# Where the row maxima of an attention are computed, and three of four chunks handed over inside it

## What was changed

The steps of the units are computed anew: each unit has an estimated VectorE time (0.115 us and 2 x its keys / 960), and all units are laid out at the smallest even rates of that time per step with which every group's maxima are done 4 steps ahead of its start. In the full attentions all units are equal, and the formula gives the steps that they had.

After the last unit, steps without units remain at the end of an attention. In eleven of them a handover now does, for chunks 0 to 2, what the next stages did: turn the contexts (`keep`), project them and add the residual (`out`), statistics and norm, and turn the normed tokens (`turn`). The last chunk follows at the start of the next stage. This holds for the causal attention into the full one, and for both full attentions into their experts; `project_out` remains after the linear attention alone. The load of the experts' first weights (2 MB) is started in the attention's end instead of at the experts' start. The attention has 24 more semaphores, and the experts 4 more.

```diff
-    units, at = [], []
+    units, made = [], [0.0]
     for i, (b, g) in enumerate(groups):
-        first = len(units)
 ...
-        n = len(units) - first
-        at += [start[i] - keys[b] - GAP + k * keys[b] // n for k in range(n)]
-    for k in range(len(units) - 1, 0, -1):
-        at[k - 1] = min(at[k - 1], at[k])
-    begin = at[0]
+        made += [made[-1] + 0.115 + 2 * u[4] / 960 for u in shapes]
+
+    due = [(start[i] - GAP, made[max(k for k, u in enumerate(units) if u[0] == i) + 1]) for i in range(len(groups))]
+    begin = -keys[0] - GAP
+    at, corner = [], (begin, 0.0)
+    while len(at) < len(units):
+        rate, to = max(((w - corner[1]) / (t - corner[0]), (t, w)) for t, w in due if t > corner[0])
+        while len(at) < len(units) and made[len(at) + 1] <= to[1] + 1e-9:
+            at.append(min(to[0] - 1, math.floor(corner[0] + (made[len(at)] - corner[1]) / rate + 1e-6)))
+        corner = to
+    for k in range(len(units) - 1, -1, -1):
+        at[k] = min([at[k], start[units[k][0]] - GAP - 1] + at[k + 1:k + 2])
+    tail = at[-1] + 1
...
+    hand = {}
+    for k, op in enumerate((("keep", 0), ("out", 0), ("keep", 1), ("out", 1), ("turn", 0), ("keep", 2), ("out", 2), ("turn", 1), None, None,
+                            ("turn", 2))):
+        hand[tail + 1 + k] = op or ("", 0)
...
+    class Handover:
+        def pe_keep(self, pe, k, c):
+            if k:
+                pe.wait_ge(self.s["te"], k)
+            for i in range(CT):
+                ins = pe.transpose(bank(self.banks[0])[:, P * i:P * i + P], XH[:, (CT * c + i) * P:(CT * c + i + 1) * P], IDF[:, :])
+            ins.then_inc(self.s["t"], 1)
+        def act_keep(self, act, k):
+            act.wait_ge(self.s["t"], k + 1)
...
+            act.copy(self.kept[k % 2], bank(self.banks[0])).then_inc(self.s["te"], 1)
+        def pe_out(self, pe, k):
+            pe.wait_ge(self.s["te"], k + 1)
...
+            for i in range(CT):
+                ins = pe.matmul(bank(self.banks[1])[:, P * i:P * i + P], self.kept[k % 2][:, P * i:P * i + P], self.W, start=True, stop=True)
+            ins.then_inc(self.s["o"], 1)
+        def dve_out(self, dve, k, c):
+            dve.wait_ge(self.s["o"], k + 1)
+            dve.tensor_tensor(self.dst[:, a], bank(self.banks[1]), self.dst[:, a], ALU.add).then_inc(self.s["oe"], 1)
...                                        # bn_stats and bn_aggr of the chunk's four tiles
+        def pool_rstd(self, pool, k, c):   # variance + epsilon, to the power -1/2
+        def dve_norm(self, dve, k, c):     # (x - mean) * rstd into XH
+        def pe_turn(self, pe, k, c):
+            pe.wait_ge(self.s["xh"], CT * (k + 1))
...
+            for i in range(CT):
+                ins = pe.transpose(bank(self.banks[2])[:, P * i:P * i + P], XH[:, (CT * c + i) * P:(CT * c + i + 1) * P], IDF[:, :])
+        def act_turn(self, act, k, c):
+            act.wait_ge(self.s["tt"], k + 1)
+            act.activation(self.turned(c), bank(self.banks[2]), ACT.Identity, bias=self.bias, scale=self.scale).then_inc(self.s["xt"], 1)
...                                        # attention, SyncE
+                if not causal:
+                    sp.wait_ge(s["pv"], start[n_groups - 2])
+                    sp.dma_start(W1S.rearrange("p (e f) -> p e f", f=FFN), w1.rearrange("e p f -> p e f")).then_inc(s_w1, 16)
...                                        # attention, TensorE, at the end of each step
+                    op = hand.get(st)
+                    if op and op[0] == "keep":
+                        if op[1] == 0:
+                            pe.wait_ge(s["max"], len(units))
+                        pe.wait_ge(s["done"], QUADS * (op[1] + 1))
+                        after.pe_keep(pe, op[1], op[1])
+                    elif op and op[0] == "out":
+                        after.pe_out(pe, op[1])
+                    elif op and op[0] == "turn":
+                        after.pe_turn(pe, op[1], op[1])
...                                        # experts, TensorE
-                for c in range(CHUNKS):
-                    pe.wait_ge(s["xh"], CT * (c + 1))
...
+                last.pe_keep(pe, 0, CHUNKS - 1)
+                last.pe_out(pe, 0)
                 for t in range(TILES):
-                    if t % CT == 0:
-                        pe.wait_ge(s["xt"], t // CT + 1)
+                    if t == CT * (CHUNKS - 1):
+                        last.pe_turn(pe, 0, CHUNKS - 1)
+                        pe.wait_ge(s["g_xt"], 1)
                     pe.matmul(bank(4)[:, 10 * t:10 * t + 10], XTT[:, P * t:P * t + P], GC[:, :], start=True, stop=True).then_inc(s["lg"], 1)
-                pe.wait_ge(s["w"], 32)
+                pe.wait_ge(s["w"], 16)
...
     def ffn(tag):
         attention(False, tag)
-        project_out(FW[:, 3 * D:4 * D], U, U)
         experts(tag)

     attention(True)
-    project_out(AW[:, 3 * D:4 * D], X, X)
     ffn("first")
```

More of the change, by code:

```diff
@@ L1 @@
+import math
 from contextlib import ExitStack
@@ L101, in attention_schedule @@
     assert sent == len(duos)
-    return keys, groups, start, steps, units, early, duos, sched
+    hand = {}
+    for k, op in enumerate((("keep", 0), ("out", 0), ("keep", 1), ("out", 1), ("turn", 0), ("keep", 2), ("out", 2), ("turn", 1), None, None,
+                            ("turn", 2))):
+        hand[tail + 1 + k] = op or ("", 0)
+    return keys, groups, start, steps, units, early, duos, sched, hand
 def build(nc, x, a_wq, a_wk, a_wv, a_wo, l_wqkv, l_bqkv, l_wo, l_bo, ln1_g, ln1_b, f_wqkv, f_bqkv,
@@ L193, in build @@
     n_sel = 1 + 12
-    s_w2 = sem("w2_loaded")
+    s_w1, s_w2 = sem("w1_loaded"), sem("w2_loaded")
+    W1S = QT[:, :].bitcast(F32)[:, 0:EXPERTS * FFN]
     w2v = W2S[:, :].rearrange("p (e c d) -> p e c d", c=FC, d=D)
@@ L308, in prepare_linear @@
         EXQ = [arena(8192 + 1024 * p, 1024) for p in range(2)]
-        XT = [arena(11264 + 512 * c, 512) for c in range(CHUNKS)]
+        XTL = [arena(11264 + 512 * c, 512) for c in range(CHUNKS)]
         TB = [bank(0), bank(1)]
@@ L379, in project @@
                     for i in range(CT):
-                        lhs = XT[c][:, P * i:P * i + P]
+                        lhs = XTL[c][:, P * i:P * i + P]
                         pe.matmul(G[p][:, 256 * i:256 * i + 256], lhs, W[:, 0:2 * D], start=True, stop=True)
@@ L397, in _ @@
                     act.wait_ge(s["turned"], c + 1)
-                    act.copy(XT[c], TB[c % 2]).then_inc(s["xt"], 1)
+                    act.copy(XTL[c], TB[c % 2]).then_inc(s["xt"], 1)
                 for c in range(CHUNKS):
@@ L404, in _, with __init__ @@
                     act.activation(R1[c % 2], QK[c % 2], ACT.Relu).then_inc(s["relu"], 1)
+    HAND = ("t", "te", "o", "oe", "st", "mv", "ve", "rstd", "xh", "tt", "xt")
+    class Handover:
+        def __init__(self, s, first, W, dst, twice, turned, scale, bias, banks, kept):
+            self.s = {n: s[f"{first}_{n}"] for n in HAND}
+            self.W, self.dst, self.twice, self.turned, self.scale, self.bias = W, dst, twice, turned, scale, bias
+            self.banks, self.kept = banks, kept
+        def pe_keep(self, pe, k, c):
[6 more added lines that the diff above has]
+            act.wait_ge(self.s["t"], k + 1)
+            if k >= 2:
+                act.wait_ge(self.s["o"], k - 1)
+            act.copy(self.kept[k % 2], bank(self.banks[0])).then_inc(self.s["te"], 1)
+        def pe_out(self, pe, k):
+            pe.wait_ge(self.s["te"], k + 1)
+            if k:
+                pe.wait_ge(self.s["oe"], k)
+            for i in range(CT):
+                ins = pe.matmul(bank(self.banks[1])[:, P * i:P * i + P], self.kept[k % 2][:, P * i:P * i + P], self.W, start=True, stop=True)
+            ins.then_inc(self.s["o"], 1)
+        def dve_out(self, dve, k, c):
+            a = slice(CHUNK * c, CHUNK * c + CHUNK)
+            dve.wait_ge(self.s["o"], k + 1)
+            dve.tensor_tensor(self.dst[:, a], bank(self.banks[1]), self.dst[:, a], ALU.add).then_inc(self.s["oe"], 1)
+            dve.wait_ge(self.s["oe"], k + 1)
+            for i in range(CT * c, CT * c + CT):
+                dve.bn_stats(ST6[:, 6 * i:6 * i + 6], self.dst[:, i * P:(i + 1) * P]).then_inc(self.s["st"], 1)
+            dve.wait_ge(self.s["st"], CT * (k + 1))
+            for i in range(CT * c, CT * c + CT):
+                dve.bn_aggr(MV[:, 2 * i:2 * i + 2], ST6[:, 6 * i:6 * i + 6]).then_inc(self.s["mv"], 1)
+        def pool_rstd(self, pool, k, c):
+            v = slice(CT * c, CT * c + CT)
+            var = MV[:, :].rearrange("p (t two) -> p t two", two=2)[:, v, 1]
+            pool.wait_ge(self.s["mv"], CT * (k + 1))
+            if self.twice:
+                pool.tensor_scalar(VE[:, v], var, 1.0 + 1e-5, 1e-10, ALU.mult, ALU.add).then_inc(self.s["ve"], 1)
+            else:
+                pool.tensor_scalar(VE[:, v], var, 1e-5, None, ALU.add).then_inc(self.s["ve"], 1)
+            pool.wait_ge(self.s["ve"], k + 1)
```

(139 more changed lines are left out.)

2 lines of the change are left out of this document (removed).

## What the kernel has to compute

```python
def _L0_attn_a_ref(x, Wq, Wk, Wv, Wo):            # 16 heads of 8
    attn = jnp.einsum('bhqd,bhkd->bhqk', Q, K) * SCALE
    attn = jnp.where(causal, attn, -jnp.inf)
    attn = jax.nn.softmax(attn, axis=-1)          # needs the maximum of each row
    out = jnp.einsum('bhqk,bhkd->bhqd', attn, V)
    return out.transpose(0, 2, 1, 3).reshape(B, S, D_MODEL) @ Wo.T

def _L0_ffn_ref(x, ...):
    xn = _ln(x, ln1_g, ln1_b)                     # first norm: into the full attention
    ...                                           # the same attention without the mask
    x = x + ctx @ Wo + bo
    xn2 = _ln(x, ln2_g, ln2_b)                    # second norm: into the experts
    probs = jax.nn.softmax(xt @ gate_w, axis=-1)
    ...                                           # one of 8 experts for each token, and a shared one
    return x + ff.reshape(b, s, d)

x = x + _L0_attn_a_ref(_layernorm(x, axis=-1), ...)
x = x + _L0_ffn_ref(_layernorm(x, axis=-1), ...)
x = x + _L0_attn_b_ref(_layernorm(x, axis=-1), ...)
x = x + _L0_ffn_ref(_layernorm(x, axis=-1), ...)
```

## Baseline

| what | before |
|---|---|
| time, median of 3 runs | 2393.4 us (2392.47 to 2395.67) |
| the profiled execution's own time | 2392.61 us |
| its span in the trace | 2390.9 us |
| TensorE busy | 2126.1 us (89%) |
| VectorE busy | 1817.0 us (76%) |
| ScalarE busy | 1710.6 us (72%) |
| GpSimd busy | 316.7 us (13%) |
| mean granted TensorE clock | 0.956 of full speed |

### One profiled run, no edit

How to read it: one execution, slowest core, us unless ns; L and a number is a source line. 1 busy time by engine, 2 the same in 40 slices (tenths; PEclk the granted TensorE clock), 3 DMA queues, 4 the chain that set the end, 5 groups by cost and what they waited for, 6 DMA issues and landing times. The chain is left out here.

```text
span 2390.9 us, 38093 instructions
## 1 busy us (share of the span) xinstructions
PE 2126.1 (89%) x14223; PEld 732.7 (31%) x14223; DVE 1817.0 (76%) x2237; ACT 1710.6 (72%) x3432; POOL 316.7 (13%) x571
## 2 busy tenths in 40 slices
PE   6888989978999999999976959699999999998687
PEld 3332222233222222222225845422222222222365
DVE  6567898717799999999905459588999999995333
ACT  4676868856788888888872523468888888888443
POOL 3211110114000000000004065220000000000122
PEclk9999999989999999999997879899999999999788
DMA  2000000000001000000001100000100000000111
GB/s 66 2 2 1 2 2 1 2 1 1 1 1 41 1 2 1 1 1 1 2 1 60 47 21 1 1 1 1 41 1 2 1 2 1 2 1 1 40 53 53
DMA packets 39203, 27.75 MB, mean 12 GB/s; under 512 B 5005, under 2 KB 35706, under 8 KB 39034
## 3 DMA queue, kind: packets, MB, share of 16 engines
q1 hardware_dynamic: 36986, 21.28, 3.1%
q0 software_dynamic: 2048, 4.20, 0.6%
HBM read 16.88 MB, written 7.86 MB: 10 GB/s over the span
## 5 line engine op out<-in xcount | busy, mean ns | idle before, releaser
L712 DVE TENSOR_REDUCE MX<-PS 128x2 f32<-128x1024 f32 (+2 forms) x1344 | 1525.1, 1181 | 163.8 <-PE PS L640 131.3
L767 ACT ACTIVATE AR<-PS 128x512 f32<-128x512 f32 (+2 forms) x2688 | 1349.0, 589 | 198.0 <-PE PS L660 197.6
L660 PE MATMUL PS<-QT,KT 64*128 64x512 bf16 (+2 forms) x2688 | 812.2, 375 | 79.3 <-ACT AR L767 35.3
L640 PE MATMUL PS<-KT,QT 64*128 64x512 bf16 (+3 forms) x2688 | 845.5, 378 | 31.2 <-DVE MX L712 26.6
L673 PE MATMUL PS<-AR,V 128*9 128x512 f32 (+3 forms) x5376 | 685.4, 582 | 0.8 <-POOL AR L743 0.6
L660 PEld LDWEIGHTS PS<-QT,KT 64*128 64x128 bf16 x2688 | 205.8, 94 | 854.2 <-ACT AR L767 689.7
L640 PEld LDWEIGHTS PS<-KT,QT 64*128 64x128 bf16 x2688 | 192.2, 93 | 247.5 <-DVE MX L712 224.6
L585 PE MATMUL PS<-AR,W2S 128*128 128x512 bf16 x576 | 140.9, 382 | 1.9 <-DVE AR L560 1.4
L673 PEld LDWEIGHTS PS<-AR,V 128*9 128x9 f32 x5376 | 79.8, 88 | 151.9 <-issue 133.0
L750 DVE RECIPROCAL RC<-AR 128x16 f32<-128x16 f32 x48 | 11.7, 244 | 150.5 <-ACT AR L780 150.5
L731 POOL CAST MP<-NM 128x16 bf16<-128x16 f32 x48 | 9.5, 198 | 824.0 <-DVE NM L719 824.0
(11 more groups left out here) (191 smaller groups left out, 1447.0 us busy)
## 6 DMA issues: line engine op xcount, KB each, us to landing
W2S<-in_L_ffn_W_dram SPq DMA_DIRECT2D x16, 256.0 KB, 4.6
QT<-in_L_ffn_W_dram SPq DMA_DIRECT2D x2, 2048.0 KB, 8.2
AR<-slot_in_dram SPq DMA_DIRECT2D x12, 256.0 KB, 4.8
slot_out_dram<-AR SPq DMA_DIRECT2D x48, 64.0 KB, 1.5
slot_in_dram<-QT SPq DMA_DIRECT2D x1, 1536.0 KB, 7.5
QT<-AR SPq DMA_DIRECT2D x96, 6.0 KB
X<-in_L_attn_a_x_dram SPq DMA_DIRECT2D x4, 256.0 KB, 3.9
out_dram<-X SPq DMA_DIRECT2D x1, 1024.0 KB, 5.1
```

The costliest lines, as they stand in the source:

```text
L640: ins = pe.matmul(dst, q, k, start=True, stop=not diagonal)
L660: pe.matmul(dst[:, lo:CHUNK], k, q, start=True, stop=True).then_inc(s["filled"], 1)
L712: dve.tensor_reduce(mx_[:, i % 2, tt, 2 * pair:2 * pair + 2, part], src, AX.X, ALU.max).then_inc(s["max"], 1)
L767: act.activation(dst, SB[n % 3][:, lo:CHUNK], ACT.Exp, scale=SCALE).then_inc(s["drained"], 1)
```

## On the chip

Slower: a run takes 51.7% more time than it did.

| what | before | after |
|---|---|---|
| time, median | 2394.53 us (4 runs, 2392.47 to 2396.34) | 3631.47 us (4 runs, 3627.12 to 3635.97) |
| after / before | | 1.517, 95% interval 1.514 to 1.519 |
| span of the profiled execution | 2390.9 us | 3634.2 us |
| VectorE busy | 1817.0 us (76%) | 1785.4 us (49%) |
| ScalarE busy | 1710.6 us (72%) | 1714.2 us (47%) |

The account below looks back on a forecast made before the run. The prediction took TensorE and VectorE to share the limit in the causal attention. Piles 14, causal seam 14 and expert seams 29, less 24 for last steps, gave 33 us saved: 2360 us, range 2338 to 2378, chance 0.93 for faster.

Parts of the forecast that it names:

- The full attentions keep their units' steps: Full attentions: unit steps stay as before, so the change acts only in the causal attention and at three seams.
- Piles of ten units in the causal attention: Causal attention, block boundaries: three piles where two groups' units share one step; removing them saves 4 to 5 us each, 14 in all.
- The seam after the causal attention: Last causal context to first projection: 19.6 us shrink to 5 with one chunk left, 14 us saved.
- The seams into the experts: Each full attention's end into its experts: 31.4 us shrink to 17, 14 to 15 saved, twice: 29 us.
- The price in the last steps: Attentions' last steps: three chunks cost TensorE 6.6 us, charged as about 8 us per attention, 24 us for three.
- The sum of the parts as understood: Whole kernel: 14 + 14 + 29 - 24 = 33 us saved, 2360 us, faster.
- The way named to the other side: Nine handover operations each add a 2 us wait, even placement gives nothing: 43 saved, 78 paid, 2428 us; slower given 0.04.

## Review

### Why the prediction was wrong

Main cause of the measured outcome: the new steps are not even. The sum that should run over all units stands still within a group, so in the full attentions 31 of a group's 32 units fall into one step. With the new steps alone, no handover, the kernel took 3672.5 us; with the handover alone, at the old steps, 2374.8 us; with both, and the sum made to run on (and one bound, so that no unit is placed ahead of its keys), 2361.8 us.

How a pile costs time: TensorE takes its matmuls in the order of its queue, and two PSUM buffers let it be two units ahead of VectorE. Behind the pile stand the next step's scores. VectorE needs 35.16 us for the 31 units, and ScalarE stood idle 32.22 us of it, waiting for one score tile whose own buffers were long free. Afterwards VectorE stood idle while the steps ran (21.21 us before the next pile, and 16.02 us before that). Two engines that had worked side by side now work in turns: 35 us of maxima and, after them, the group's steps, 72 to 78 us for a group instead of 39.3. Of the excess, 31.9 us for each of the 32 groups (32.22 less the usual 0.31), 1021 us if all are alike, is this wait (28 of them read 32.2 us in the trace; the first two of each attention, which hold up other work of ScalarE, 35.2 and 34.0); 178 us came in the causal attention, whose units fall into piles of up to eight, and which also carries 8 to 10 us of handover. That leaves 44 us of the profile's 1243, put here to the clock after the piles less what the seams gave back; the two were not measured apart there. That the clock has a part the trace shows: behind one pile the granted clock is 0.50 and three steps take 3.65 instead of 2.37 us, and that group takes 77.7 us where the one ahead of it takes 74.0. The Trainium skill says in "TensorE: Matmul & The Clock Gate", section "Step-by-step: what each phase is for", that TensorE may fetch weight loads forward but keeps its matmuls in program order; the trace agrees, with 32 us of score matmuls held back behind units that waited.

Point by point:

- "The full attentions keep their units' steps": wrong, and the step that failed. It rested on what the formula seemed meant to give, without working out the steps for a single group. Instead 31 of each group's 32 units stand in one step, and 1079 of the profile's 1243 us arose between the causal attention's end and the end of the second full attention.
- Piles of ten units in the causal attention cost 4 to 5 us each, 14 us in all: the change makes no even steps; its piles became more instead of fewer, and the causal attention ended 178 us later. With even steps the total agrees in part by luck. Even steps without the handover took 2379 us in five of ten executions, 14 us less, and with the handover 13 us less than the old steps with it (2361.8 against 2374.8). But up to the causal attention's third last context the traces show only 9.0 and 9.6 us saved, some 3 us for each pile on average. The other 3.4 us of the second pair's 13.0 in the causal attention arose where the old steps' profiled execution had 1.2 GHz for 6 us and the even steps' had not.
- The seam after the causal attention, 5 us left: measured 5.9. The prediction wrote 19.6 us for before, where 533.34 less 514.16 is 19.2. The saving reaches the first unit as 16.5 us (46.2 to 29.7), against 14 forecast.
- The seams into the experts, 17 us left: measured 17.1 and, for the first, 14.2 us saved.
- The price in the last steps, 8 us in each attention: with the old steps and the handover alone, measured 9.9 in the causal one, with the clock at 1.2 GHz for 6 us of it, and 7.8 in the first full one; 5.9 in the causal one with even steps, where the clock stayed whole.
- The sum of the parts as understood, 33 us saved and 2360 us: with the running sum mended the kernel took 2361.8 us. The mechanism of the terms held, but for another kernel than the one that was changed, and that the sum fits within 2 us is partly luck: of the piles' 14 us the traces show 9 to 10.
- The way named to the other side, waits in the handover and 2428 us, did not happen: with the handover alone the kernel became 18 us faster.

### What to carry to other kernels

A schedule that is computed must be read by its result: count what lands in each step for one group of each kind before any time is put to it, and distrust a running total whose terms are built in one list. Where an engine takes its work in order and has n buffers towards the next engine, all beyond n of a pile is time in which everything behind it stands still, even though every engine's busy share says that there is room; spread such work to the rate of its buffers. When two engines' idle times both rise and neither has become slower, look whether they have begun to work in turns.

### What the runs showed of the hardware that was not expected

TensorE's lower clock came after short idle times only, and stayed while TensorE was busy. At the end of the causal attention with even steps and no handover, the granted clock fell between 464 and 466 us of the trace; in the 14 us ahead of it (450 to 464) TensorE's longest idle time in the records was 0.62 us:

```profile
462.00:464.00 2.00, 0.91 (x6) 0.22 (x4) 0.00 (x0) 0.96 (x2) 0.47 (x1) 1.00 0.00 0
464.00:466.00 2.00, 1.44 (x12) 0.40 (x11) 0.00 (x0) 2.00 (x6) 0.00 (x0) 0.92 0.00 0
466.00:468.00 2.00, 1.86 (x9) 0.23 (x9) 0.00 (x0) 1.55 (x4) 0.00 (x0) 0.50 0.00 0
```

These are windows (stretch, its length, busy time of PE, PEld, DVE, ACT, POOL, then granted clock). It stayed at 1.2 GHz for some 33 us with TensorE 92 to 93% busy, and the last group took 10.5 us more than before; the other half of that kernel's executions was 11 us faster. The handover's transposes and projections in these steps are no sure cure: with even steps the profiled execution kept 2.4 GHz, with the old steps it fell to 1.2 GHz from 478 to 484 us of the trace. With the full attentions' units in piles of eight, too, the lower level held with TensorE busy for 9.31 of 10.10 us (windows again):

```profile
1035.00:1043.00 8.00, 5.27 (x28) 0.98 (x26) 7.23 (x7) 2.06 (x4) 0.00 (x0) 0.71 0.00 1
1043.90:1054.00 10.10, 9.31 (x34) 0.93 (x33) 1.11 (x1) 6.17 (x12) 0.00 (x0) 0.50 0.01 2
```

The first row is a pile, the second the steps after it.

The norm of four tiles at the start of the experts took 5.29 us beside GpSimd's addition of 4.59 us, where the same operation in the attention's last steps took 1.11 us:

```profile
1940.12 1.11 DVE L480 TENSOR_SCALAR XH<-U,MV,RSTD 128x128 f32<-128x128 f32 x4 [1.53 <-issue]
```

The two engines met there as they had before the change, when the norm of eight tiles took 6.42 us beside an addition of 4.50.
